# Norm ahead of two expert stages: root by ACT, reciprocal by DVE, scaling by POOL

## The diff under test

The eps is put in a column `eps_col`, which is the last argument of `Norm` and the bias of the root. `act_root` computes the square root of var/D + eps on ACT, `dve_rstd` its reciprocal on DVE, and the product of centred rows and reciprocal is formed by POOL. `dve_scale` is renamed to `scale` and takes the engine (its callers in other stages pass DVE as before). New waits hold the centring and the reciprocal of a chunk until the scaling four chunks earlier is done, and the root until the reciprocal four chunks earlier is done.

```diff
-    def dve_scale(self, dve, s, k, out, normed):
+    def scale(self, eng, s, k, out, normed):
         n = self.rows
-        dve.wait_ge(self.rstd_ready, k)
-        dve.tensor_tensor(out, self.cen[s][0:n], over_features(self.rstd[s][0:n, :]), ALU.mult).then_inc(normed, 1)
+        eng.wait_ge(self.rstd_ready, k)
+        eng.tensor_tensor(out, self.cen[s][0:n], over_features(self.rstd[s][0:n, :]), ALU.mult).then_inc(normed, 1)
...
@@ -1415,7 +1415,8 @@
     with Scope(nc, name) as sc:
         slots = range(DEEP)
         x, xn = ([sc.sb(f"{n}{s}", [P, LC, D]) for s in slots] for n in ("x", "xn"))
-        norm = Norm(sc, "norm", P, LC, EPS, powers[:, 0, :], slots=DEEP)
+        eps_col = sc.sb("eps_col", [P, 1])
+        norm = Norm(sc, "norm", P, LC, EPS, eps_col, slots=DEEP)
         turn_ps = [sc.bank(f"turn_ps{s}") for s in slots]
         x_in = [sc.sem(f"x_in{s}") for s in slots]
         normed, turned, kept = sc.sem("normed"), sc.sem("turned"), sc.sem("kept")
@@ -1442,7 +1443,7 @@
                     for half, tile in enumerate(chunk_of(h, job_number(t, s))):
                         sp.dma_start(x[s][half * B:(half + 1) * B, :, :].rearrange("p r d -> p (r d)"),
                                      tile).then_inc(x_in[s], 16)
-                sp.wait_ge(zeroed, 1)
+                sp.wait_ge(zeroed, 2)
                 for par in range(2):
                     sp.dma_start(w[par * D:(par + 1) * D, par, :], io[w_gate[0]]).then_inc(weights_in, 16)
                 sp.dma_start(bias[:, :], io[w_gate[1]].partition_broadcast(P)).then_inc(weights_in, 16)
@@ -1483,23 +1484,30 @@
                     wait_reuse(act, scored, t, s, slots=DEEP)
                     act.activation(now[s][:, :], turn_ps[s][:, 0:COLS], ACT.Copy).then_inc(now_ready, 1)
                     act.activation(out, turn_ps[s][:, 0:COLS], ACT.Copy).then_inc(kept, 1)
-                run(act, [(0, square), (TURN, keep)])
+
+                def root(t, s):
+                    wait_reuse(act, norm.rstd_ready, t, s, slots=DEEP)
+                    norm.act_root(act, s, job_number(t, s) + 1)
+                act.wait_ge(zeroed, 2)
+                run(act, [(0, square), (1, root), (TURN, keep)])
 
             @block.vector
             def _(dve):
                 dve.memset(w[:, :, :], 0.0).then_inc(zeroed, 1)
+                dve.memset(eps_col[:, :], EPS).then_inc(zeroed, 1)
                 dve.wait_ge(weights_in, 48)
 
                 def centre(t, s):
                     dve.wait_ge(x_in[s], t * 32 + 32)
+                    wait_reuse(dve, normed, t, s, slots=DEEP)
                     norm.dve_centre(dve, s, job_number(t, s) + 1, x[s][:, :, :])
 
                 def variance(t, s):
-                    norm.dve_variance_eps(dve, s, job_number(t, s) + 1)
-
-                def scale(t, s):
-                    wait_reuse(dve, turned, t, s, slots=DEEP)
-                    norm.dve_scale(dve, s, job_number(t, s) + 1, xn[s][:, :, :], normed)
+                    norm.dve_variance(dve, s, job_number(t, s) + 1)
+
+                def rstd(t, s):
+                    wait_reuse(dve, normed, t, s, slots=DEEP)
+                    norm.dve_rstd(dve, s, job_number(t, s) + 1)
 
                 def keep_scores(t, s):
                     n = job_number(t, s)
@@ -1507,13 +1515,14 @@
                     dve.tensor_tensor(logits[:, bass.ds(n * LC, LC), :],
                                       score_ps[s][:, 0:LC * experts].rearrange("t (r e) -> t r e", e=experts),
                                       over_tiles(bias[:, :], LC), ALU.add).then_inc(logits_ready, 1)
-                run(dve, [(0, centre), (1, variance), (2, scale), (TURN + 2, keep_scores)])
+                run(dve, [(0, centre), (1, variance), (2, rstd), (TURN + 2, keep_scores)])
 
             @block.gpsimd
             def _(pool):
-                def rstd(t, s):
-                    norm.pool_rstd(pool, s, job_number(t, s) + 1)
-                run(pool, [(1, rstd)])
+                def scale(t, s):
+                    wait_reuse(pool, turned, t, s, slots=DEEP)
+                    norm.scale(pool, s, job_number(t, s) + 1, xn[s][:, :, :], normed)
+                run(pool, [(2, scale)])
 
 
 def top_two(nc, name, logits, weights, experts, softmax_first):
```

More of the change, by code:

```diff
@@ L461, in scale @@
                     dve.wait_ge(stored[s], t * 2 * MOVED)
-                    norm.dve_scale(dve, s % 2, job(t, s) + 1, xn[s][0:HALF], normed)
+                    norm.scale(dve, s % 2, job(t, s) + 1, xn[s][0:HALF], normed)
                 run(dve, [(2, keep_energy), (3, scale), (2, coefficients), (2, centre), (2, variance)])
@@ L1350, in scale1 @@
                     norm1.dve_rstd(dve, s % 2, job(t, s) + 1)
-                    norm1.dve_scale(dve, s % 2, job(t, s) + 1, y1[s % 2][0:HALF], normed1)
+                    norm1.scale(dve, s % 2, job(t, s) + 1, y1[s % 2][0:HALF], normed1)
                 def scale2(t, s):
@@ L1355, in scale2 @@
                     norm2.dve_rstd(dve, s % 2, k)
-                    norm2.dve_scale(dve, s % 2, k, y2[s % 2][0:HALF], normed2)
+                    norm2.scale(dve, s % 2, k, y2[s % 2][0:HALF], normed2)
                     dve.wait_ge(normed2, k)
@@ L2125, in scale @@
                     wait_reuse(dve, turned, t, s)
-                    norm.dve_scale(dve, s, number(t, s) + 1, xm[s][:, :, :], normed)
+                    norm.scale(dve, s, number(t, s) + 1, xm[s][:, :, :], normed)
                 pipeline(dve, CHUNKS, SLOTS, [(3, keep_qk(dve, 0, 1)), (2, scale), (0, centre), (3, keep_qk(dve, 1, 1)),
```

## The computation

```python
def _layernorm(x, axis=-1, eps=1e-05):
    m = jnp.mean(x, axis=axis, keepdims=True)
    v = jnp.var(x, axis=axis, keepdims=True)
    return (x - m) / jnp.sqrt(v + eps)
...
    h = _L0_tok_ref(x, ...)                                  # (64, 248, 64)
    h = h + _L0_attn_ref(_layernorm(h, axis=-1), ...)        # Mamba block
    h = h + _L0_ffn_ref(_layernorm(h, axis=-1), ...)         # 4 experts; scores = xn @ gW + gb
    h = h + _L1_attn_ref(_layernorm(h, axis=-1), ...)
    h = h + _L1_ffn_ref(_layernorm(h, axis=-1), ...)         # 8 experts; scores = xn @ Wg.T + bg
```

## The kernel as it stood

| | before |
|---|---|
| median of 3 runs | 3730.3 us |
| profiled execution, own time | 3720.45 us |
| profiled execution, span | 3718.6 us |
| granted TensorE clock, mean | 0.914 of full speed |
| busy: PE, DVE, POOL, ACT | 87%, 73%, 58%, 51% |
| first scaling to last scaling, pre1 | 2241.7 to 2294.4 us |
| first scaling to last scaling, pre3 | 3056.3 to 3109.3 us |

### Profiler output for the unedited kernel

The page is one execution under the profiler, slowest core; times in us unless marked ns, Lnnn a source line. Parts: engine busy times, 40 slices in busy tenths (PEclk is TensorE's granted clock), DMA queues, the critical chain, the costliest instruction groups (busy, mean ns, idle before and its releaser), DMA issues. The chain is left out here.

```text
span 3718.6 us, 71471 instructions
## 1 busy us (share of the span) xinstructions
PE 3242.4 (87%) x20426; PEld 1975.1 (53%) x20426; DVE 2709.5 (73%) x3850; ACT 1902.9 (51%) x3820; POOL 2168.1 (58%) x1311
## 2 busy tenths in 40 slices
PE   8969985888888888888888685999898985999999
PEld 4445543454554454454445474566576864555555
DVE  2459986999999999999999587344454236656565
ACT  2237764666666666666666463444343543334343
POOL 2237776999999999999999553222221112222222
PEclk9979987999999999999999895999898985999999
DMA  2224445666665656666666341100100113333332
GB/s 83 77 98 170 173 169 178 188 191 187 189 190 188 192 190 188 190 188 187 189 190 190 91 108 48 26 25 25 30 26 23 44 50 67 78 71 72 72 71 59
DMA packets 274493, 443.43 MB, mean 119 GB/s; under 512 B 123256, under 2 KB 206568, under 8 KB 266216
## 3 DMA queue, kind: packets, MB, share of 16 engines
q1 hardware_dynamic: 274408, 442.37, 39.7%
HBM read 358.44 MB, written 79.74 MB: 118 GB/s over the span
## 5 line engine op out<-in xcount | busy, mean ns | idle before, releaser
L1137 POOL TENSOR_TENSOR scan.part<-scan.state,scan.bc 128x992 f32<-128x992 f32 x512 | 1156.3, 2299 | 55.3 <-DVE scan.state L1086 27.6
L893 PE MATMUL scan.y_ps<-scan.part,keep.ident 128*128 128x496 f32 x2048 | 987.4, 622 | 65.9 <-POOL scan.part L1137 65.5
L989 ACT ACTIVATE scan.decay_ps<-scan.ins,scan.a_neg 128x494 f32<-128x494 f32 x768 | 513.1, 673 | 450.5 <-DVE scan.state L1086 450.4
L893 PEld LDWEIGHTS scan.y_ps<-scan.part,keep.ident 128*128 128x128 f32 x2048 | 387.3, 203 | 554.1 <-issue 345.3
L1086 DVE TENSOR_TENSOR_SCAN scan.state<-scan.decay_ps,scan.drive 128x496 f32<-128x496 f32 x576 | 645.3, 1164 | 9.0 <-ACT scan.decay_ps L989 9.0
L2572 POOL TENSOR_TENSOR moe2.accT<-moe2.accT,moe2.wy 128x256 f32<-128x256 f32 x217 | 157.1, 724 | 442.0 <-DVE moe2.wy L2539 442.0
L2496 ACT ACTIVATE moe2.hid<-moe2.hid_ps,moe2.b 128x256 f32<-128x256 f32 x496 | 207.8, 470 | 341.9 <-PE moe2.hid_ps L2445 341.9
L2528 DVE TENSOR_SCALAR moe2.hid<-moe2.hid_ps,moe2.b 128x256 f32<-128x256 f32 x496 | 217.2, 479 | 189.6 <-PE moe2.hid_ps L2445 189.5
L1064 DVE TENSOR_TENSOR scan.drive<-scan.dtu_ps,scan.bc 128x992 f32<-128x992 f32 x288 | 334.8, 1163 | 8.1 <-ACT scan.dtu_ps L974 7.9
L938 PEld LDWEIGHTS scan.shared_ps<-scan.diag,scan.dtuT 124*128 124x128 f32 x2048 | 250.6, 193 | 79.0 <-issue 76.9
L2445 PE MATMUL moe2.hid_ps<-moe2.now,moe2.w 64*128 64x256 f32 x1984 | 283.7, 405 | 5.4 <-ACT moe2.now L2509 5.4
(11 more groups left out here) (284 smaller groups left out, 5234.4 us busy)
## 6 DMA issues: line engine op xcount, KB each, us to landing
scan.bc<-rates SPq DMA_DIRECT2D x384, 496.0 KB, 4.4
scan.ins<-spill SPq DMA_DIRECT2D x32, 1488.0 KB, 8.0
spill<-min.kept SPq DMA_DIRECT2D x32, 992.0 KB
scan.bc<-rates SPq DMA_DIRECT2D x128, 248.0 KB, 3.7
moe2.gates<-spread SPq DMA_DIRECT2D x62, 512.0 KB, 6.2
spill<-min.steps SPq DMA_DIRECT2D x32, 496.0 KB
tok.xt<-xT SPq DMA_DIRECT2D x16, 512.0 KB, 4.4
min.x<-turned.normT SPq DMA_DIRECT2D x32, 124.0 KB, 2.4
```

The lines of the kernel that those rows point to most:

```text
L893: last = pe.matmul(y_ps[:, k, 0:PAIR], ident[:, :], part[n % DEPTH][:, k, :], start=False, stop=(n == STATES - 1), skip_group_check=True)
L989: act.activation((kept_decay if n in PE_DRIVES else decay)[k][:, :, 1:L], dt[:, :, 1:L], ACT.Exp, scale=a_neg[:, k, n:n + 1]).then_inc(dec ...
L1137: pool.tensor_tensor(part[n % DEPTH][:, :, :], state[n % DEPTH][:, :, :], over_tiles(bc[n % RING][:, 1, :], KH), ALU.mult).then_inc(parted, 1)
```

## A guess before measuring

DVE was taken to set the pace of both gating stages; 0.33 us less over 31 chunks gives 20.6 us for both, less table load and hand-off, net 19.5 us, so 3711 us, range 3702 to 3721.

## Measured

The edit saved 0.56% of the run time.

The changed kernel takes 3706.53 us (median of 5 runs, 3706.16 to 3708.36) against 3727.5 us (5 runs) for the kernel before. The ratio is 0.9944, 95% interval 0.9930 to 0.9959: 15 to 26 us less, or 0.6% of the kernel.

The account below looks back on a forecast made before the run.

Parts of the forecast that it names:

- the small affine step leaves DVE, a reciprocal comes, and the two about cancel: On DVE in both gating stages: affine step leaves, a reciprocal of 196 ns for 8 columns comes, net about nothing.
- The scaling: the turn of DVE: In both gating stages: moving the scaling off DVE takes 0.34 us from the pace, leaving DVE 1.35 to 1.40 us per chunk.
- The pace of the stage: In pre1 and pre3: from about 1.73 us to 1.40 us per chunk, 10.3 us a stage over 31 chunks.
- SyncE's issue of two loads: Loads of a chunk in the gating stages: issuing two takes SyncE 1.22 us, within 15% of the other engines named.
- a table load of 1.28 us: On ACT in the second gating stage: loading the root's table costs 1.28 us if it isn't hidden.
- an extra hand-off: At the start of the gating stage: one more hand-off costs under a microsecond.
- an addition of the same shape: On POOL: such an addition takes 725 ns, so the scaling costs POOL less than its work before.
- Two table loads per chunk: Rival on ACT: root shares no table with squares and copies, 2.57 us per chunk, 3870 us total; chance of slower 0.04.
- ACT or PE hold the pace at 1.6 us: Milder rival in both gating stages: ACT's order or PE sets 1.6 us per chunk, total 3722 us; chance of same 0.09.

## Looking back

### Why the prediction was right in its sum, and where its steps missed

The measured 3706.53 us lies inside the forecast range of 3702 to 3721 us. The forecast fall was 19.5 us; the two stages gave 15.9 us in the traces and the medians 21 us, with an interval of 15 to 26 us.

**The main cause.** DVE (the vector engine) set the pace of both stages, with six instructions per chunk of 128 by 256 elements. The change shortened its turn, the time from one chunk's first sum to the next, from 1.74 to 1.39 us where nothing waits, in two ways. Arranged by the two halves of the change, both stages together took:

| whole stages pre1 + pre3 | power on POOL | root on ACT, reciprocal on DVE |
|---|---|---|
| scaling on DVE | 131.8 us | 121.2 us |
| scaling on POOL | 131.4 us | 115.9 us |

Root and reciprocal alone gave 10.6 us, the scaling on top of them 5.3 us, and the scaling without them 0.4 us. The larger share is not the one that the forecast was built on.

**The step that failed: the small affine step leaves DVE, a reciprocal comes, and the two about cancel.** They cancel only in busy time (170 and 164 ns). The affine step waited for the variance sum that stood directly ahead of it on DVE and started 0.45 us after it; an instruction that doesn't wait for the sum starts 0.31 to 0.33 us after it. The reciprocal takes ACT's root of an older chunk, so this gap closes. With nothing changed but the order on DVE, the affine step moved behind the addition of the gate scores, the stages fell by 6.8 us (125.0 in place of 131.8 us) with power and scaling where they had been. So most of the 10.6 us comes from the order on DVE. In pre1 DVE's turns fell by 3.3 us with the new order: about 2 us is the wait behind the sum, which the addition now fills (0.08 us in each of 25 turns), and about 1.3 us is a gap ahead of the scaling and at the loop's edge, whose cause was not tested. With root and reciprocal in place the turns fell by 5.1 us, 3.95 us of it directly behind the sum. Of the other 3.8 us, 2.7 us are in pre1: there DVE's turns got shorter by another 1.8 us in all (1.66 to 1.60 us outside the loop), and the wait for POOL's last two powers at the stage's end, 0.8 us, went away with them. In pre3 a table load takes part of this back.

**The scaling: the turn of DVE.** Its departure was to take 0.34 us off a turn of 1.73 us and leave 1.35 to 1.40 us. The new turn is 1.39 us where nothing waits, but by another sum: 1.73 less 0.34 for the scaling and 0.12 for the gap behind the sum is 1.27 us, and 0.13 us came back because DVE's centring is stretched from 0.42 to 0.55 us where POOL's scaling runs beside it. With POOL's scaling cut to a quarter the centring took 425 ns again and the turn 1.26 to 1.27 us. That the turn fell into the forecast range is luck: two terms of nearly the same size were missing, with opposite signs. The stretch comes only where the two meet, so on the mean of pre1 it is 0.07 us per chunk (492 in place of 425 ns).

**The pace of the stage.** It was put at 1.73 us before and 1.40 us after. By first to last scaling over 30 it was 1.76 (pre1) and 1.77 us (pre3) before, as turns in the loop of the program took 1.86 us on the mean, and it came out at 1.45 and 1.47 us (43.4 and 44.0 us). The forecast had SyncE's issue of two loads at 1.22 us per chunk and saw no limit in it. But with half of the loads left out the kernel ran at 1.36 us per chunk and the waits for data vanished but for the stage's first, and with POOL's work cut to a quarter it ran no faster than 1.43 us in pre1 although DVE's turn was shorter. The loads took over as the limit, and the traces point to their issue: in the changed kernel SyncE never waited for a free buffer (6.6 us in 14 waits in pre1 before, 16.4 us in 26 with half of the loads), and it took 1.46 and 1.50 us per chunk to issue them all, the pace of the stages. In pre1 before, the issues took 50.8 us with these waits in them, so about 44 us without. The time from issue to landing, 2.2 us on the median, was that of the kernel before. Why the issue takes so long in the loop is only partly known: 8 loads in 4.94 us at the start of pre1 are 1.24 us per chunk, and in the loop two pairs of register steps of 85 ns come on top, by estimate 1.41 us in all, under the 1.55 us between sums from the 12th to the 28th chunk of pre1. One late issue of 1.62 us explains 0.07 us of this; the rest stays open.

**A missed gain and two missed costs hid each other.** The gap behind the sum gave 0.12 us per chunk that wasn't in the forecast; the stretched centring took 0.07 us on the mean and the waits for loads 0.09 to 0.11 us per chunk (2.6 us in pre3 and 3.3 us in pre1 behind the first load). Together that leaves 0.04 to 0.06 us on top of 1.40 us, near what was measured. The fall between the first and the last scaling was forecast at 20.6 us for both stages and was 18.3 us.

**Start and end of the stages.** The forecast took off a table load of 1.28 us and under 1 us for an extra hand-off, though its net of 19.5 us takes only 1.1 us off its 20.6. The part of the stages outside the first and last scaling grew by 0.8 us in pre1 and 1.6 us in pre3, 2.4 us. The table load of 1.28 us is there in pre3 only, and DVE's turn of that moment takes 1.67 us. In pre1 no table is loaded for the root, whose last load stands in an earlier stage.

**POOL.** The forecast took 725 ns from an addition of the same shape; the scaling took 612 ns. The power cost POOL 1007 to 1137 ns. Power and scaling together keep POOL busy for 43.87 us of 48, and that is why both halves of the change are needed: with the scaling moved and the power left, nothing was gained.

**The rivals.** Two table loads per chunk, 160 us slower, would have needed root, square and copy in different tables. The trace has two more table loads in the whole kernel: the root's in pre3, and one for the exponential in the `top_two` behind it, at 3100.7 us, ahead of that stage's first instruction on DVE at 3101.1. The forecast didn't have the second, and it cost nothing that shows. Nor did ACT or PE hold the pace at 1.6 us: with half the loads gone the same engines ran at 1.36 us, at a granted clock of 0.50 as before.

### What to carry to other kernels

Cost an engine's turn by the distance between starts, and cost it separately for an instruction that waits for the result of the one just ahead of it: a 4-column step started 0.12 us later behind its own source than an unrelated one did. Putting another instruction into that gap gave 6.8 us here without any other engine. One such pair is left in every kernel of this case: the centring waits for the sum just ahead of it and starts 0.44 to 0.46 us after it; closing that gap was not tried. When several engines and the loads lie within 15% of the new pace, put the next limit into the sum: before giving work to another engine, add up what that engine already has (1007 + 629 ns filled POOL), ask which instructions of the two engines will hold each other up, and look at the issue of the loads over the whole stage. A queue that waits for buffers has slack; here the waits were gone after the change.

### What the runs showed of the hardware

DVE's centring, which has two inputs in SBUF, took 425 ns with POOL's scaling cut to a quarter, 492 ns on the mean of pre1 in the changed kernel and 542 ns with half of the loads left out, where 25 of 31 were stretched. The sums, with one large input, stayed at 405 to 420 ns on the mean. The stretched centrings end together with POOL's scaling plus a constant: the one that began 0.27 us before POOL's end took 0.55 us, one that began 0.18 us before it took 0.46, one at 0.35 took 0.63, and with the power left on POOL one at 0.60 took 0.89. Each ended 0.28 to 0.29 us after the scaling. Where POOL's scaling ended within 0.14 us of the centring's start, nothing was lost. It goes the other way too: with the power left on POOL, a scaling that began 0.06 us after a centring took 0.84 us in place of 0.61. The Trainium skill, "SBUF — State Buffer", section "Who interferes with whom", says that a DVE instruction with two SBUF inputs contends with a GpSimd instruction that reads SBUF, and that the lock on the shared ports is exclusive. The trace agrees on which instructions are hit, and the constant of 0.28 to 0.29 us is what a full block would leave: past its first 0.14 us the centring made no progress until POOL was done. DVE's affine step, a `tensor_scalar` of 128x4 with one input, was held too: with power and scaling both on POOL it took 329 ns on the mean in pre1 in place of 170.

One load of 128 KB whose outermost dimension was the 2 halves moved at 45 GB/s with 2.1 of 16 DMA engines busy, and the stages grew from 57.4 and 58.5 to 104.1 and 100.0 us; with two loads of 64 partitions each the stage drew 82 GB/s. The Trainium skill, "DMA: Bandwidth & Descriptors", section "Why a DMA increments its semaphore by 16 and not by 1", says that a hardware-generated DMA uses the largest number of engines up to 16 that divides the slowest dimension of both sides. With a slowest dimension of 2 that would be 2 engines, and the 13.4% of 16, 2.1 engines, agrees.
